# Group norm, wavelet reconstruction and residual: next-image statistics moved later, channel products woven into the row/column products

**Profile.** How to read it: one execution, slowest core, us unless ns; L and a number is a source line. 1 busy time by engine, 2 the same in 40 slices (tenths; PEclk the granted TensorE clock), 3 DMA queues, 4 the chain that set the end, 5 groups by cost and what they waited for, 6 DMA issues and landing times.

```text
span 432.0 us, 14930 instructions; the slowest of 8 cores (421.1 to 432.0 us)
## 1 busy us (share of the span) xinstructions
PE 361.1 (84%) x6200; PEld 346.1 (80%) x6200; DVE 243.8 (56%) x531; ACT 196.0 (45%) x376; POOL 20.4 (5%) x42
## 2 busy tenths in 40 slices
PE   0000887999899989999999988899999988999996
PEld 0000787999788989898899987899999988999995
DVE  2698647896456517695656519695555422333333
ACT  0010065144444595334446694244447684444471
POOL 0000300000000000000000000000000000000000
PEclk9999999899999999999999999999999999999999
DMA  7999999969999989999999989999996665555325
GB/s 202 328 338 333 317 333 330 331 223 323 287 273 298 266 301 255 327 298 344 312 341 324 348 317 275 323 304 366 332 319 226 198 205 208 222 209 198 149 101 196
DMA packets 17058, 120.71 MB, mean 279 GB/s; under 512 B 2400, under 2 KB 2912, under 8 KB 5344
## 3 DMA queue, kind: packets, MB, share of 16 engines
q1 hardware_dynamic: 12528, 87.25, 65.6%
q0 software_dynamic: 4464, 32.51, 19.0%
HBM read 86.20 MB, written 33.55 MB: 277 GB/s over the span
## 4 chain that ended last, share of the span: by engine, by line
PE 64%; issue 9%; DMA 8%; ACT 7%; SPq 7%; DVE 2%; POOL 1%; ACTq 0%; DVEq 0%; POOLq 0%
PE ps_hw L393 46%; PE ps_c L370 17%; ACT z L456 7%; DMA x_ring<-x 4%; DMA masks_sb<-masks 4%; SPq L268 3%; SPq L270 2%; DVE records L503 1%; DVE resid L632 1%; PE ps_stat L334 0%; SPq L275 0%; SPq L276 0%; PE ps_stat L349 0%; POOL taps_sb L308 0%; SPq L261 0%
## 5 line engine op out<-in xcount | busy, mean ns | idle before, releaser
L456 ACT ACTIVATE z<-ps_c 64x448 f32<-64x448 f32 (+1 forms) x310 | 157.1, 507 | 170.4 <-PE ps_c L370 165.7
L393 PE MATMUL ps_hw<-m_hw,z 128*64 128x112 f32 (+1 forms) x3296 | 225.4, 265 | 8.4 <-issue 8.2
L393 PEld LDWEIGHTS ps_hw<-m_hw,z 128*64 128x64 f32 (+1 forms) x3296 | 214.1, 151 | 14.2 <-issue 10.1
L632 DVE TENSOR_TENSOR resid<-ps_hw,resid 128x496 f32<-128x496 f32 (+2 forms) x160 | 98.9, 618 | 143.1 <-PE ps_hw L393 141.7
L370 PE MATMUL ps_c<-mc_full,x_ring 115*64 115x96 f32 x2816 | 134.8, 247 | 15.2 <-issue 7.5
L370 PEld LDWEIGHTS ps_c<-mc_full,x_ring 115*64 115x64 f32 x2816 | 123.9, 137 | 22.7 <-issue 21.1
L503 DVE BATCH_NORM_STATS2 records<-x_ring 128x6 f32<-128x512 f32 (+1 forms) x192 | 114.1, 636 | 23.8 <-DMA x_ring<-x 23.6
L326 POOL DMA_DIRECT2D out<-resid x31 | 16.7, 538 | 355.1 <-DVE resid L636 355.1
L334 PE MATMUL ps_stat<-shares,ones 128*128 128x18 f32 (+1 forms) x16 | 3.4, 293 | 30.8 <-DVE shares L543 30.8
L334 PEld LDWEIGHTS ps_stat<-shares,ones 128*128 128x128 f32 x16 | 2.6, 203 | 31.6 <-issue 30.9
L401 PE MATMUL ps_hw<-ones 128*128 128x128 f32 x64 | 9.5, 318 | 11.0 <-DVE records L503 11.0
(11 more groups left out here) (28 smaller groups left out, 24.2 us busy)
## 6 DMA issues: line engine op xcount, KB each, us to landing
x_ring<-x SPq DMA_DIRECT2D x24, 1408.0 KB, 12.8
resid<-resid_in SPq DMA_DIRECT2D x32, 1024.0 KB, 14.8
out<-resid POOLq DMA_DIRECT2D x31, 1024.0 KB, 10.7
x_extra<-extra SPq DMA_DIRECT2D x4, 1504.0 KB, 20.7
x_ring<-x SPq DMA_DIRECT2D x8, 640.0 KB, 20.2
x_ring<-x SPq DMA_DIRECT2D x6, 768.0 KB, 19.5
x_ring<-x SPq DMA_DIRECT2D x2, 512.0 KB, 21.3
out<-resid SPq DMA_DIRECT2D x1, 608.0 KB, 3.4
```

The costliest lines, as they stand in the source:

```text
L393: mm = nc.tensor.matmul(ps_hw[g % BANKS_HW][at:at + step, i * OWN:i * OWN + N1], z[:, FIRST[j] + i, at:at + step], m_hw[:, (n + 1) % 2, :] ...
L456: ins = nc.scalar.activation(to[:, :, q, :], src[q * 64:q * 64 + 64, 0:n * CO].rearrange("p (n c) -> p n c", c=CO), ACT.Copy)
L632: ins = nc.vector.tensor_tensor(r, src[:, 0:size], r, ALU.add)
```

**Starting point.**

- time before, median of 3 runs: 431.64 us (429.81 to 434.86)
- the profiled execution's own time: 433.5 us
- its span, slowest core: 432.0 us
- TensorE (PE) busy: 361.1 us, 84%
- VectorE (DVE) busy: 243.8 us, 56%
- ScalarE (ACT) busy: 196.0 us, 45%
- moved by DMA: 120.71 MB, 279 GB/s over the span

**Reference program.**

```python
def _recon_axis(s, w, h0, h1, axis):   # halves of the axis -> upsampled, filtered, added
    ...
    y = _corr_valid(up[0], h0) + _corr_valid(up[1], h1)
    return jnp.moveaxis(y, -1, axis)

def _L0_conv_ref(x, h):
    ...
    for axis in range(1, x.ndim):
        s, w = jnp.split(out, 2, axis=axis)
        out = _recon_axis(s, w, h0, h1, axis)
    return out

def _gn(v, G=32, eps=1e-5):
    g = v.reshape(B_, H_, W_, G, C_ // G)
    m = jnp.mean(g, axis=(1, 2, 4), keepdims=True)
    s = jnp.var(g, axis=(1, 2, 4), keepdims=True)
    return ((g - m) / jnp.sqrt(s + eps)).reshape(v.shape)

x = x + _L0_conv_ref(_gn(x), L0_conv_h)
```

**Patch.** Channel products of the next image: units 0 and 1 were made together in the last unit of the image before; now unit 0 alone is made there, and unit 1 in unit 0 of its own image, one range ahead of each row/column range. Other units' products follow their row/column ranges by `BEHIND` (the first one after range 3, the others after range 4), or, in the last image from unit 1 on, one range after one range. Row/column products in halves now include unit 0 of every image. Statistics of the next image are placed by a new `STATS`, later for most units and with the extra records spread; the shift's and the moments' sums come behind the additions of a unit, `SHIFT_AT` is 5 instead of 3. The load of the extra values is issued at unit 2 instead of unit 0.

```diff
-SHIFT_AT = 3
+SHIFT_AT = 5
 SUMS_UNIT = UNITS - 2
-STATS = [(0, 1), (2, 3), (4,), (5,), (6,), (7,), (), ()]
+MORE = UNITS
+STATS = {
+    0: [[(0, j), (1, j)] for j in range(5)],
+    1: [[], [], [(2, 0)], [(2, 1), (2, 2)], [(2, 3), (2, 4)]],
+    2: [[(3, 0)], [(3, 1)], [(3, 2), (3, 3)], [(3, 4), (4, 0)], [(4, 1), (4, 2)]],
+    3: [[(4, 3), (4, 4)], [(MORE, 0), (MORE, 1)], [(5, 0), (MORE, 2)], [(5, 1), (5, 2)], [(5, 3), (5, 4)]],
+    4: [[(MORE, 3), (MORE, 4)], [(MORE, 5), (MORE, 6)], [(MORE, 7), (6, 0)], [(6, 1), (6, 2)], [(6, 3), (6, 4)]],
+    5: [[(7, j)] for j in range(5)],
+}
+BEHIND = ((), (), (), (0,), (1, 2, 3, 4))
...
-                if u == 0 and b + 1 < B:
+                if u == 2 and b + 1 < B:
                     load_extra(b + 1)
...
-                return b + 1 == B or n + 1 == STRIPS or (b, n) == (0, 0) or j >= 3
+                return b + 1 == B or n + 1 == STRIPS or n == 0 or j >= 3
...
-                    if n == SHIFT_AT and b + 1 < B:
+                    following = b + 1 < B
+                    if n == SHIFT_AT and following:
                         shift_sums(b + 1)
-                    if n == SUMS_UNIT and b + 1 < B:
-                        moment_sums(b + 1)
+                    if b and n == 0:
+                        channels(b, 1, 0)
                     for j in range(RANGES):
+                        if n == SUMS_UNIT and j == 1 and following:
+                            moment_sums(b + 1)
+                        if b and n == 0 and j + 1 < RANGES:
+                            channels(b, 1, j + 1)
                         if (b, n) != (0, 0):
                             rows_columns(b, n, j)
-                        if n + 1 == STRIPS and b + 1 < B:
-
+                        if n + 1 == STRIPS and following:
                             if j == 0:
                                 channel_matrix(b + 1)
-                            for r in ((), (0,), (1,), (2,), (3, 4))[j]:
-                                for k in range(2):
-                                    channels(b + 1, k, r)
-                    if n + 2 < STRIPS:
-                        for j in range(RANGES):
-                            channels(b, n + 2, j)
-
+                            else:
+                                channels(b + 1, 0, j - 1)
+                        if n + 2 < STRIPS:
+
+                            for r in (j,) if b + 1 == B and n else BEHIND[j]:
+                                channels(b, n + 2, r)
+                    if n + 1 == STRIPS and following:
+                        channels(b + 1, 0, RANGES - 1)
...
-                    for k in range(1 if b == 0 else 2):
-                        put_range(b, k, j)
+                    put_range(b, 0, j)
                     keep_first(b, j)
-                for k in range(2, STRIPS):
+                for k in range(2 if b == 0 else 1, STRIPS):
...
-                    ahead = n == SUMS_UNIT and following
+                    chain = n == SUMS_UNIT and following
                     for j in range(RANGES):
                         add_range(b, n, j)
...
-                        if ahead and j == 2:
+                        if chain and j == 1:
                             variance(b + 1)
+                        if chain and j == 3:
                             scale_matrix(b + 1)
...
-                        if following and n + 1 == SUMS_UNIT and j == 2:
-                            sum_moments(b + 1)
                         if following and n == SHIFT_AT and j == 2:
                             pick_shift(b + 1)
...
-                    if n + 2 == SHIFT_AT and following:
+                    if n + 1 == SHIFT_AT and following:
                         sum_shift(b + 1)
+                    if n + 1 == SUMS_UNIT and following:
+                        sum_moments(b + 1)
```

More of the change, by code:

```diff
@@ L224, in c_count @@
         def c_count(b, k, j):
-            return (b * STRIPS + (0 if k < 2 else k)) * RANGES + (2 * j + k if k < 2 else j) + 1
+            return (b * STRIPS + (0 if (b, k) < (0, 2) else k)) * RANGES + (2 * j + k if (b, k) < (0, 2) else j) + 1
         def z_count(b, k, j):
@@ L234, in unit_of @@
             b, r = divmod(g, STRIPS * RANGES)
-            return (b, r % 2, r // 2) if r < 2 * RANGES else (b, *divmod(r, RANGES))
+            return (b, r % 2, r // 2) if g < 2 * RANGES else (b, *divmod(r, RANGES))
         def hw_count(b, n, j):
@@ L522, in unit_stats, with extra_stats @@
                     ins.then_inc(recorded, 1)
[L524 to L528, removed]
+            def extra_stats(b, n):
+                if n == 0:
+                    dve.wait_ge(extra_loaded, 16 * (b + 1))
+                ins = record(RA + RB + n, x_extra[:, n * 2 * NE:(n + 1) * 2 * NE])
+                if n + 1 == RE:
+                    ins.then_inc(extra_used, 1)
             rec = records[:, :, :].rearrange("p k (s r) -> p r (k s)", r=3)
@@ L552, in sum_shift @@
                 dve.wait_ge(recorded, b * UNITS + SHIFT_UNITS)
+                dve.wait_ge(extra_used, b + 1)
                 sum_kinds(1, rec[:, 1:2], SHIFT_UNITS).then_inc(shift_shares_ready, 1)
@@ L643, in _ @@
                 if u == 1:
-                    extra_stats(0)
+                    for n in range(RE):
+                        extra_stats(0, n)
                 if u + 1 == SHIFT_UNITS:
@@ L669, in _ @@
                             matrix_out(b + 1)
[L670 to L674, removed]
-                        if following and n + 1 == SUMS_UNIT and j == 2:
-                            sum_moments(b + 1)
                         if following and n == SHIFT_AT and j == 2:
                             pick_shift(b + 1)
-                    if (b, n) == (0, 0):
[L680 to L684, removed]
-                    if n + 2 == SHIFT_AT and following:
+                        if following and n in STATS and (b, n) != (0, 0):
+                            for u, piece in STATS[n][j]:
+                                if u == MORE:
+                                    extra_stats(b + 1, piece)
+                                else:
+                                    unit_stats((b + 1) * UNITS + u, piece)
+                    if (b, n) == (0, 0):
+                        for of_range in STATS[0]:
+                            for u, piece in of_range:
+                                unit_stats(UNITS + u, piece)
+                    if n + 1 == SHIFT_AT and following:
                         sum_shift(b + 1)
+                    if n + 1 == SUMS_UNIT and following:
+                        sum_moments(b + 1)
 def lay_out(x, core):
```

**After the run.** The kernel now needs 1.7% more time.

The changed kernel takes 439.0 us (median of 4 runs, 437.5 to 439.58) where the kernel before takes 430.73 us beside it: a ratio of 1.0169, 95% interval [1.012, 1.0218]. It is slower by about 8 us, where 422 us were forecast. The profiled execution took 438.62 us, and its slowest core spans 437.0 us.

The account below looks back on a forecast made before the run. TensorE was taken to bound the kernel from about 46 us on, leaving gaps to win. Terms summed to at most 18 us; counting half of 13 to 14 us in images 0 to 2 and all of image 3 gave 422 us, range 412 to 432.

Parts of the forecast that it names:

- the term for the change of image: At three image changes, 64 products in one block take 4.2 us where 2.7 would do; weaving saves up to 4.5 us in all.
- what was forecast in the last image: Image 3: weaving channel products between row/column ranges hides ScalarE's copies, 6 units of 0.5 us, about 3 us.
- at most 0.5 us a unit: Images 0 to 2: only the block's first range moves forward, but the same wait shrinks; at most 18 units, 9 us.
- half of 13 to 14 us: Images 0 to 2: only half the gain counted, since on busy DMA engines a faster TensorE meets loads that come no sooner.
- "issue" gaps: Gaps in TensorE's work that the prediction said would stay; no gain was counted for them.
- The busy DMA: DMA share 1.00 in the middle, 0.53 only after 325 us, so loads come no sooner in images 0 to 2.
- The strongest way to be slower: Later statistics and sums on saturated DMA delay the next image's matrix some 3 us at three changes: about 438 us; slower 0.11.
- VectorE's waits for loads: Later statistics free VectorE from 13.7 us of waits for loads, which hardly held TensorE.
- the halves in unit 0: Row/column products in halves in unit 0 of images 1 and 2 might give 1 us more each.

**Why the prediction was wrong.**

**The main cause.** At each of the three changes of image TensorE waits about 3.05 us for ScalarE. The change makes units 0 and 1 of an image one after the other, and ScalarE, which works in program order, now copies all five ranges of unit 0, and keeps each of them in the stash, a second copy for the end of the image (0.84 to 0.95 us apiece), before it copies the first range of unit 1, which unit 0's row/column products need. In the slowest core the three waits sum to 9.2 us. With nothing changed but ScalarE's order (each keeping copy behind unit 1's copy of the same range) they sum to 3.0 us, and the time falls from 1.0169 [1.012, 1.0218] of the kernel before to 1.0002 [0.9965, 1.0038].

**The second cause.** The load of the extra values for the statistics, moved from unit 0 to unit 2, is now issued behind a wait of the sync queue for a ring slot, a buffer that is free once the channel products of its unit are done. At the change of image the DMA engines, otherwise full, run dry (share 0.30 from 248 to 252 us), the last loads of the next image come late, and with them the statistics: TensorE waits 5.6 us in the slowest core for the sums. With that line alone put back those waits are gone; the ratio is then 1.0107 [1.0031, 1.0183], which noise can't tell from 1.0169. That the line costs time shows with ScalarE's order put back too, 1.0002 against 0.9901 [0.9866, 0.9936], and on the kernel before, where the statistics' new places cost 1.0249 [1.0177, 1.032] with the load moved and 0.9989 [0.9949, 1.0028] without.

**The step that failed** is the term for the change of image: "weaving unit 1 into unit 0's ranges saves up to 1.5 us each". It counted TensorE's products and ScalarE's copies of banks, but not the keeping copies, which stood in the page of the kernel before and which the diff moved ahead of unit 1:

```profile
L463 ACT ACTIVATE stash<-z 64x768 f32<-64x768 f32 (+1 forms) x20 | 17.7, 887 | 0.8
```

From unit 6 to unit 1 of the next image the stretch grew from 34.1 to 37.2 us (medians over all cores and changes; 36.1 to 41.6 at the second change in the slowest cores), some 3 us more at a place where up to 1.5 us were to be saved.

**What was right.** The weaving saves what was forecast in the last image: 10.34 us became 9.78 us for a unit, 0.56 where 0.5 was said (in five units, not six: unit 2 is not woven range by range). In images 0 to 2 the forecast said at most 0.5 us a unit and counted half of it, and a unit went from 11.32 to 11.03 us, 0.29. That the half comes out is luck: it was taken off for late loads, and TensorE waits for no load in these units.

**What didn't arrive.** The forecast counted on 9.6 us in all (its own terms, half of 13 to 14 us and 4.5 us, sum to about 11). With the two prices undone about 4 us of it show. The change of image returns nothing even then: on cores whose clock stayed up, the stretch from unit 6 to unit 1 is 34.1 us before (median of cores 0 and 5) and 35.7 us with both undone (cores 2 and 5). And TensorE's short "issue" gaps, before which it waits for nothing that the profile shows and which the forecast said would stay, grew on these cores from 6.7 and 7.4 us to 13.1 and 14.4 us behind 60 us. What makes them is not shown.

**The busy DMA.** The forecast saw that the DMA engines were full until 325 us and concluded only that a faster TensorE would meet loads that come no sooner. It did not ask whether the change itself empties them. The load's move stood in the diff as one changed digit, and was in no term of the sum.

**The other side.** The strongest way to be slower was named as late statistics on a busy DMA, 3 us at each of three changes, 438 us. The time came out there by luck, on another road: late sums with the load in its place cost nothing measurable (0.9989), and the larger part is ScalarE's order. That VectorE's waits for loads would be freed (13.7 us before) failed by the same load: they are 16.2 us in the slowest core of the changed kernel, and 0.6 us with the load put back.

**What stays open.** How much the lower clock adds. With TensorE kept busy by idle products in the wait for ScalarE the clock held there, but the ratio was 1.0127 [1.0073, 1.0181], which can't be told from the change's own; the "issue" gaps grew in that run. Open too is what the halves in unit 0, forecast at 1 us each, are worth alone: no run parts them from the weaving.

**What to carry to other kernels.**

When products are reordered on one engine, write down the new order of every engine that works in program order and find the first instruction that the next stage needs: side work in front of it (here copies that nobody needs for a whole image) moves onto the path. A load that needs nothing should be issued ahead of a wait, not behind it: on a queue that issues in order, its place decides whether the DMA engines stay full while the queue waits.

**What the runs showed of the hardware.**

The same wait lowers the granted clock on some cores and not on others. In one execution of the changed kernel cores 4 and 5 each waited for ScalarE three times, with the longest wait 3.1 us and 9.2 and 8.8 us in all. The view by core (span, mean granted clock), and the first of these waits on core 5:

```profile
core 4: 437.0 us, clock 0.965
core 5: 422.1 us, clock 0.996
```

```profile
154.28 1.56 PE L403 MATMUL ps_hw<-m_hw,z 128*64 128x112 f32 x28 [3.06 <-ACT z L471]
```

Behind that wait of 3.06 us the 28 half products run at the full clock, in 1.56 us; behind the same 3.06 us at the second change core 4 took 2.88 us for them. On core 4 the clock fell behind all three waits, on core 5 behind the third alone. A mean of 0.965 with the two levels of 1.0 and 0.5 means about 2 x 0.035 x 437 = 31 us at 1.2 GHz, against 3 us on core 5. With the same 6280 products TensorE is busy 366.0 us on core 4 and 355.5 us on core 5, which is 10.5 us of the 14.9 us between their spans. On core 4 the clock also fell behind the shorter wait of 1.70 us for the statistics' sums, where 102 products took 8.55 us; at the first change of image, without such a wait, they took 6.93. The Trainium skill says on the page "TensorE: Matmul & The Clock Gate", section "What's actually happening", that the throttled state is the default and activity releases it; the trace agrees, with 0.55 from 256 to 260 us behind the wait and 1.00 from 264 us on. That a fall so visible in single instructions and between cores returned no measurable time when the wait was filled (1.0127 against 1.0169) was not expected.
